# Second attention: scores of two quarters made together on the two row halves of TensorE's array, masked and maximised in one VectorE operation each

**Trace summary.** How to read it: one execution, slowest core, us unless ns; L and a number is a source line. 1 busy time by engine, 2 the same in 40 slices (tenths; PEclk the granted TensorE clock), 3 DMA queues, 4 the chain that set the end, 5 groups by cost and what they waited for, 6 DMA issues and landing times. The chain is left out here.

```text
span 823.8 us, 16196 instructions
## 1 busy us (share of the span) xinstructions
PE 691.5 (84%) x5215; PEld 536.4 (65%) x5215; DVE 565.8 (69%) x1179; ACT 508.5 (62%) x1161; POOL 326.8 (40%) x332
## 2 busy tenths in 40 slices
PE   4367667559999999995997999999999829999990
PEld 2245445437877888884785888888888616676760
DVE  7689899985688878767865467888878643333333
ACT  3677787627887888882554577777777504444440
POOL 3545566672203222201221343655665441323230
PEclk9856887857999999997998599999999959999996
DMA  4695444311577776504000002402110011111105
GB/s 121 147 222 129 85 93 103 60 21 44 141 149 150 149 149 128 136 1 138 3 1 0 10 5 85 148 13 70 45 48 19 15 39 35 41 43 43 42 22 153
DMA packets 121687, 62.63 MB, mean 76 GB/s; under 512 B 66051, under 2 KB 109958, under 8 KB 121489
## 3 DMA queue, kind: packets, MB, share of 16 engines
q1 hardware_dynamic: 117232, 56.44, 29.6%
q0 software_dynamic: 2272, 4.27, 1.4%
q10 hardware_dynamic: 2112, 1.05, 0.4%
HBM read 41.15 MB, written 19.99 MB: 74 GB/s over the span
## 5 line engine op out<-in xcount | busy, mean ns | idle before, releaser
L1017 DVE TENSOR_TENSOR b_in_lo<-b_inner,b_in_hi 128x512 fp32r<-128x512 f32 x128 | 97.2, 793 | 42.5 <-ACT b_in_hi L958 42.3
L970 ACT ACTIVATE b_inner<-b_up,b_b_now 128x512 f32<-128x512 f32 x128 | 87.7, 688 | 32.8 <-PE b_up L720 31.4
L608 POOL TENSOR_TENSOR a_prob<-a_expd,a_rtotal 128x1024 f32<-128x1024 f32 x32 | 75.7, 2366 | 52.8 <-DVE a_rtotal L522 52.8
L1785 ACT ACTIVATE f_expd<-f_s,f_negmax 128x128 f32<-128x128 f32 x256 | 90.4, 371 | 8.6 <-DVE f_negmax L1883 8.6
L2030 DVE TENSOR_TENSOR f_expd<-f_expd,f_t 128x512 f32<-128x512 f32 x39 | 26.8, 688 | 84.7 <-PE f_t L1739 84.7
L1609 PE MATMUL f_s<-kT,qT 64*128 64x128 f32 x512 | 78.4, 298 | 2.7 <-ACT f_expd L1785 2.7
L958 ACT ACTIVATE b_in_hi<-b_inner 128x512 fp32r<-128x512 f32 x128 | 79.9, 633 | 0.0
L1583 POOL DMA_INDIRECT expert_rows<-f_prob,f_val x39 | 38.3, 982 | 97.2 <-DVE f_prob L2037 97.2
L1609 PEld LDWEIGHTS f_s<-kT,qT 64*128 64x128 f32 x512 | 65.8, 199 | 13.4 <-issue 9.3
L519 DVE TENSOR_REDUCE a_total<-a_expd 128x64 f32<-128x1024 f32 x32 | 62.8, 1962 | 8.0 <-ACT a_expd L561 8.0
L1878 DVE COPY_PREDICATED_SCALAR f_s<-f_mask,f_fill 128x512 f32 x64 | 48.0, 750 | 27.1 <-issue 26.6
(11 more groups left out here) (251 smaller groups left out, 1795.5 us busy)
## 6 DMA issues: line engine op xcount, KB each, us to landing
b_gate_rows<-gate_rows SPq DMA_DIRECT2D x8, 1024.0 KB, 8.2
sorted_rows<-b_empty SPq DMA_DIRECT2D x11, 726.0 KB, 14.0
kn<-k_parts SPq DMA_DIRECT2D x16, 288.0 KB
qn<-q_parts SPq DMA_DIRECT2D x16, 288.0 KB
b_w<-in_W_dram SPq DMA_DIRECT2D x14, 256.0 KB, 7.6
f_val<-sorted_rows SPq DMA_DIRECT2D x39, 66.0 KB, 1.8
kT<-in_Wg_dram SPq DMA_DIRECT2D x1, 2048.0 KB, 8.1
qT<-in_Wu_dram SPq DMA_DIRECT2D x1, 2048.0 KB, 9.4
```

The lines of the kernel that those rows point to most:

```text
L608: g.tensor_tensor(prob[:, b, :, half * HT:half * HT + HT], expd[:, b, half, :, :], rtotal[:, half, :].unsqueeze(1).broadcast_to([P, H, HT] ...
L970: a.activation(inner[:, k % 2, c, :], up_ps[:, c, :], ACT.Gelu, bias=b1_now[:, b, c:c + 1]).then_inc(innered, 1)
L1017: v.tensor_tensor(in_lo[:, k % 2, c, :], inner[:, k % 2, c, :], in_hi[:, k % 2, c, :].bitcast(F32), ALU.subtract).then_inc(in_lo_done, 1)
L1785: ins = a.activation(expd[:, q, j, :], s_ps[:, q % 2, j, :], ACT.Exp, bias=negmax[:, q, j:j + 1], accum_out=total[:, q, j:j + 1])
```

**Starting point.**

| | before |
|---|---|
| median of 3 runs | 822.63 us (820.26 to 822.86) |
| profiled execution: time, span | 825.56 us, 823.8 us |
| busy over the span: TensorE, VectorE, ScalarE, GpSimd | 84%, 69%, 62%, 40% |
| chain that ended last: TensorE's share | 39% |
| of it on the scores, on transpositions, on the mix | 8%, 4%, 4% |

**Reference program.**

```python
def _L1_xattn_ref(Q, K, V, attnMask, wQ_w, wQ_b, wK_w, wK_b, wV_w, wV_b, wOut_w, wOut_b):
    B, S, D = (4, 256, 128)
    H, DK, DV = (16, 64, 64)
    N = Q.shape[0]
    q = (Q @ wQ_w.T + wQ_b).reshape(N, -1, H, DK).transpose(0, 2, 1, 3)
    k = (K @ wK_w.T + wK_b).reshape(N, -1, H, DK).transpose(0, 2, 1, 3)
    v = (V @ wV_w.T + wV_b).reshape(N, -1, H, DV).transpose(0, 2, 1, 3)
    scale = 1.0 / np.sqrt(DK).astype(np.float32)
    scores = jnp.einsum('bhqd,bhkd->bhqk', q, k) * scale
    scores = jnp.where(attnMask[:, None, :, :], jnp.float32(-10000.0), scores)
    attns = jax.nn.softmax(scores, axis=-1)
    out = jnp.einsum('bhqk,bhkd->bhqd', attns, v)
    out = out.transpose(0, 2, 1, 3).reshape(N, -1, DV * H)
    return out @ wOut_w.T + wOut_b
```

**Patch.** The scores of a half of a batch (two quarters) are made in one go: for every head index, a matmul on rows 0 to 63 and one on rows 64 to 127, into different banks. The scores now have four banks, one for each quarter; the transpositions and the mix have one each, so the waits before a transposition and before a mix are on the copy just before it. VectorE masks and maximises two quarters in one operation each. The exponentials, reciprocals, products, transpositions and copies stay one for each quarter and in their slots. In the experts' stage behind it the same eight banks are used under other names.

```diff
-        s_ps = ctx.enter_context(nc.psum_tensor("f_s", [P, 2, HQ, T], F32))
-        t_ps = ctx.enter_context(nc.psum_tensor("f_t", [P, 2, HQ, T], F32))
-        o_ps = ctx.enter_context(nc.psum_tensor("f_o", [P, 2, NC // 2, T], F32))
+        s_ps = ctx.enter_context(nc.psum_tensor("f_s", [P, 4, HQ, T], F32))
+        t_ps = ctx.enter_context(nc.psum_tensor("f_t", [P, HQ, T], F32))
+        o_ps = ctx.enter_context(nc.psum_tensor("f_o", [P, NC // 2, T], F32))
...
-                def scores(n, b, q):
-                    if not (n == 0 and q < 2):
-                        t.wait_ge(exped, n * NQ + (q - 1))
+                def scores(n, half):
+
+                    if n > 0:
+                        t.wait_ge(exped, n * NQ + 2 * half - 2)
                     cols = slice(n * T, n * T + T)
                     for j in range(HQ):
-                        m, rows = head(q, j) // 2, slice(q % 2 * DK, q % 2 * DK + DK)
-                        ins = t.matmul(s_ps[:, q % 2, j, :], qT[rows, m, cols], kT[rows, m, cols],
-                                       start=True, stop=True)
-                    ins.then_inc(scored, 1)
+                        m = head(2 * half, j) // 2
+                        for side in range(2):
+                            rows = slice(side * DK, side * DK + DK)
+                            ins = t.matmul(s_ps[:, 2 * half + side, j, :], qT[rows, m, cols], kT[rows, m, cols],
+                                           start=True, stop=True)
+                            if j == HQ - 1:
+                                ins.then_inc(scored, 1)
 
                 def turn(n, b, q):
                     t.wait_ge(probed, n * NQ + (q + 1))
-                    if not (n == 0 and q < 2):
-                        t.wait_ge(probTed, n * NQ + (q - 1))
+                    if not (n == 0 and q == 0):
+                        t.wait_ge(probTed, n * NQ + q)
                     for j in range(HQ):
-                        ins = t.transpose(t_ps[:, q % 2, j, :], probs[q][:, j, :], ident[:])
+                        ins = t.transpose(t_ps[:, j, :], probs[q][:, j, :], ident[:])
                     ins.then_inc(turned, 1)
...
-                    if n > 0:
-                        t.wait_ge(outTed, 2 * n + half - 1)
+                    if not (n == 0 and half == 0):
+                        t.wait_ge(outTed, 2 * n + half)
...
-                    if slot < SLOTS:
-                        scores(n, n % 2, q)
+                    if slot < SLOTS and q % 2 == 0:
+                        scores(n, q // 2)
...
-                def maximum(n, b, q):
-                    if q == 0:
+                def maximum(n, b, half):
+                    if half == 0:
                         batch.wait_loaded(v, n, b)
-                    v.wait_ge(scored, n * NQ + (q + 1))
+                    pair = slice(2 * half, 2 * half + 2)
+                    s_pair = s_ps[:, pair, :, :].rearrange("p q h t -> p (q h) t")
+                    v.wait_ge(scored, n * NQ + (2 * half + 2))
                     v.memset(tick[:], 0.0)
-                    v.copy_predicated(s_ps[:, q % 2, :, :], mask[:, b, :].unsqueeze(1).broadcast_to([P, HQ, T]),
-                                      fill[:].unsqueeze(2).broadcast_to([P, HQ, T])).then_inc(masked, 1)
-                    v.wait_ge(masked, n * NQ + (q + 1))
+                    v.copy_predicated(s_pair, mask[:, b, :].unsqueeze(1).broadcast_to([P, 2 * HQ, T]),
+                                      fill[:].unsqueeze(2).broadcast_to([P, 2 * HQ, T])).then_inc(masked, 2)
+                    v.wait_ge(masked, n * NQ + (2 * half + 2))
                     if n > 0:
-                        v.wait_ge(exped, (n - 1) * NQ + (q + 1))
-                    v.tensor_reduce(negmax[:, q, :], s_ps[:, q % 2, :, :], AX.X, ALU.max,
-                                    negate=True).then_inc(maxed, 1)
+                        v.wait_ge(exped, (n - 1) * NQ + (2 * half + 2))
+                    v.tensor_reduce(negmax[:, pair, :].rearrange("p q h -> p (q h)"), s_pair, AX.X, ALU.max,
+                                    negate=True).then_inc(maxed, 2)
...
-                    if slot < SLOTS:
-                        maximum(n, n % 2, q)
+                    if slot < SLOTS and q % 2 == 0:
+                        maximum(n, n % 2, q // 2)
```

More of the change, by code:

```diff
@@ L1420, in attend_and_mix_layer1 @@
         ysb = prob[:].rearrange("p b h t -> p (b h) t")
-        g_ps = s_ps[:].rearrange("p b h t -> p b (h t)")
-        u_ps = t_ps[:].rearrange("p b h t -> p b (h t)")
-        hT_ps, x_ps, y_ps = o_ps, r_ps, v_ps
+        g_ps = s_ps[:].rearrange("p b h t -> p b (h t)")[:, 0:2, :]
+        u_ps = s_ps[:].rearrange("p b h t -> p b (h t)")[:, 2:4, :]
+        hT_ps, x_ps, y_ps = [t_ps, o_ps], r_ps, v_ps
         w_flat = [kT[:].rearrange("p m t -> p (m t)"), qT[:].rearrange("p m t -> p (m t)")]
@@ L1630, in mix @@
                             h = head(2 * half + side, j)
-                            ins = t.matmul(o_ps[side * DK:side * DK + DK, half, j, :],
+                            ins = t.matmul(o_ps[side * DK:side * DK + DK, j, :],
                                            val[:, b, h * DK:h * DK + DK], probT[:, 2 * half + side, j, :],
@@ L1746, in turn_inner @@
                     for c in range(KF):
-                        ins = t.transpose(hT_ps[:, i % 2, c, :], inner[:, i % 2, c * P:c * P + P], ident[:])
+                        ins = t.transpose(hT_ps[i % 2][:, c, :], inner[:, i % 2, c * P:c * P + P], ident[:])
                     ins.then_inc(inner_turned, 1)
@@ L1784, in exponentials @@
                     for j in range(HQ):
-                        ins = a.activation(expd[:, q, j, :], s_ps[:, q % 2, j, :], ACT.Exp,
+                        ins = a.activation(expd[:, q, j, :], s_ps[:, q, j, :], ACT.Exp,
                                            bias=negmax[:, q, j:j + 1], accum_out=total[:, q, j:j + 1])
@@ L1792, in copy_turned @@
                         a.wait_ge(mixed, 2 * n + (q // 2 - 1))
-                    a.activation(probT[:, q, :, :], t_ps[:, q % 2, :, :], ACT.Copy).then_inc(probTed, 1)
+                    a.activation(probT[:, q, :, :], t_ps[:], ACT.Copy).then_inc(probTed, 1)
                 def copy_out(n, half):
@@ L1798, in copy_out @@
                         a.wait_ge(yed, n)
-                    a.activation(outT[:, half, :, :], o_ps[:, half, :, :], ACT.Copy).then_inc(outTed, 1)
+                    a.activation(outT[:, half, :, :], o_ps[:], ACT.Copy).then_inc(outTed, 1)
                 def copy_xn(s):
@@ L1845, in copy_inner @@
                         a.wait_ge(downed, i - 1)
-                    a.activation(innerT[:, i % 2, :, :], hT_ps[:, i % 2, :, :], ACT.Copy).then_inc(innerT_done, 1)
+                    a.activation(innerT[:, i % 2, :, :], hT_ps[i % 2][:], ACT.Copy).then_inc(innerT_done, 1)
                 a.wait_ge(yed, NB)
```

**Outcome.** New time over old: 1.026, so slower.

| | before | after |
|---|---|---|
| median | 821.44 us (813.82 to 822.86, 4 runs) | 841.86 us (837.46 to 843.42, 4 runs) |
| ratio of the times | | 1.026, 95% interval 1.018 to 1.034 |
| profiled execution: time, span | 825.56 us, 823.8 us | 837.46 us, 835.8 us |

The change makes the kernel 2.6% slower. In the trace of before TensorE ran at half the granted clock for about 24 us at the start of the stage (446 to 471 us), and that start is not the same in every trace: from 440 to 480 us the clock was 0.70 there and 0.91 in the kernel of before with single banks. The stretch from 480 to 640 us, where both kernels run steadily, is the better comparison.

A forecast was written before the change was run, and what follows sets the result against it. TensorE was taken to set the pace in the second attention. From 822.6 us, minus 35 for paired scores, plus 35 for the values wait, plus 6 for router arithmetic, gave 828 us, range 810 to 848.

The forecast's parts named there:

- TensorE sets the pace, and row halves overlap as column halves do.: Second attention: TensorE always busy; eight scores take about 1.1 us instead of 2.2, freeing at most 35 us.
- VectorE's chain grows to 3.6 us, and the values wait makes an idle of 2.2 us.: Second attention: values copy queues behind a pair's mask and maximum; TensorE's new idle eats the 2.2 us saved, +35 us.
- Router arithmetic adds 0.9 us in every second batch, 6 us in all.: Second attention: router arithmetic ahead of the longer mask delays the values copy again, some seven batches times 0.9 us.
- The single banks cost little.: Second attention: the single transposition and output banks have about a microsecond of slack and cost little.
- A lower granted clock is a further risk.: TensorE's clock, full while always busy, is lower in slices where it is busy six or seven tenths; no size given.
- The wait overlaps less than I add, 808 us.: Values wait overlaps more work; batches fall towards 11.7 us, bounded by VectorE and ScalarE, about 808 us; faster 0.32.

**Why the prediction was right, and which term it left out.**

**What happened, in one sum.** Ten steady batches of each trace, from the third output projection to the thirteenth, per batch in us:

| kernel | a batch | TensorE busy | TensorE idle | granted clock |
|---|---|---|---|---|
| before | 12.59 | 12.55 | 0.03 | 1.00 |
| changed | 14.26 | 11.69 | 2.57 | 0.89 |
| changed, but mask and maximum one quarter a slot | 11.71 | 10.43 | 1.28 | 1.00 |
| changed, but two quarter operations at the pair's place | 13.71 | 11.39 | 2.32 | 0.91 |
| changed, but the last reciprocal ahead of the pair operation | 15.31 | 12.53 | 2.78 | 0.83 |
| changed, with eight more transpositions in the wait | 13.17 | 11.27 | 1.91 | 1.00 |

Before, TensorE was busy all the time. Without the 2.2 us of scores saved it would be busy 10.4 us at full clock, as in the third row; it was busy 11.7, so 1.3 us are lost to the lower clock: 12.6 - 2.2 + 2.6 + 1.3 = 14.3. Sixteen such batches would make 27 us, more than the measured 20, since the start and the end of the stage are not steady.

The main cause of the 20 us is the VectorE half of the change. Masking and maximising two quarters ahead of the copy of the next values stops TensorE for up to 2.3 us in one piece and leaves it idle for 2.6 us a batch, which takes back what the paired scores save, and after such stops TensorE often runs part of the batch at 1.2 GHz. With VectorE back to one quarter a slot, and nothing else changed, the kernel took 802.0 us, 40 us less than the changed kernel and 2.3% under the kernel before. By the table those 40 us are in equal parts waits (2.6 us a batch fell to 1.3) and slower clock (1.3 us a batch fell to none).

**"TensorE sets the pace, and row halves overlap as column halves do."** Right: eight score matmuls take 1.16 us, as four did, and the saving is 2.2 us a batch. With the eight in the old order, four and four, the batches at full clock are 1.1 us longer (13.7 against 12.6 us).

**"VectorE's chain grows to 3.6 us, and the values wait makes an idle of 2.2 us."** Right in mechanism and size. The operations take 1.28 and 1.22 us for a pair, as forecast, and in a batch without the router's cast it is 3.5 us from the end of the second pair's scores to the second values. TensorE's idle in such batches is 2.0 to 2.1 us. Part of it shows as a wait for GpSimd's cut of the next context, which was not foreseen, but it isn't added to the rest: with the last reciprocal made earlier that wait was gone and the idle was 2.07 us, all of it for the copy.

**"Router arithmetic adds 0.9 us in every second batch, 6 us in all."** Right too: in the batches with the router's cast TensorE is idle for 3.0 to 3.4 us, where 2.2 + 0.9 = 3.1 was forecast; the mean is 2.6, forecast 2.6. The forecast's sum without a clock, 12.6 - 2.2 + 2.6 = 13.0 us a batch, is 6 us over the stage, and the three of the ten batches that had full clock throughout took 12.6 us, close to the 12.8 us that it gives for their kind.

**"The single banks cost little."** Right in the schedule it was said of: the kernel before with single banks was 1.003 (0.999 to 1.007) of itself. It may not hold for every order. With the values copy moved ahead of the pair operation the kernel took 835.7 us, only 6 us less, because the idle moved: 13.5 us of a 160 us stretch went to a new wait on the one transposition bank and 7.6 us more to the wait for GpSimd's cut. That two banks would have removed the first was not tried.

**"A lower granted clock is a further risk."** This is the step that was short: the clock was named, but with no price in the sum, which came to 828 us (828.6 before rounding). The measured 842 lies inside the range, 14 us above it. The clock fell from 1.00 to between 0.87 and 0.91 in the stage and cost 1.3 us a batch. With eight useless transpositions added in the wait it was 1.00 again and the kernel took 830.6 us, 11 us less with 0.9 us a batch of extra work; with twelve, 832.1 us. By the table the eight took 1.3 us of slow clock and 0.7 us of idle out of a batch and put 0.9 us of work in. The Trainium skill, "TensorE: Matmul & The Clock Gate", section What's actually happening, puts it that the array is throttled unless activity releases it; these runs agree in kind, with a clock of 1.00 where work was added and 0.89 without it.

**"The wait overlaps less than I add, 808 us."** That was for the whole change, and it did not come. A gain was there, but in a part of the change: 802 us, once VectorE's half was taken out.

**Fused operation or its place?** The two quarter operations, unfused but at the pair's place, gave 832.6 us: 9 us less than fused, 30 us more than one in each slot. So the place in the engine's order weighs most, and the later first result of a long operation adds to it. By the table both split about evenly between idle and slower clock: the place costs 1.0 + 1.0 us a batch, the fused operation 0.25 + 0.3 us.

**Left open.** Making the reciprocal of the last quarter ahead of the pair operation gave 854.1 us, 12 us more than the changed kernel. By the table 0.8 of the 1.05 us more a batch is slower clock and 0.2 us idle: the same waiting came in one piece instead of two, and every batch met the lower clock. What decides whether a stop is followed by the lower clock stays open, since the length of the stop alone does not: with the scores in the old order a stop of 2.35 us was followed by full speed, and in one batch of the changed kernel stops of 1.31 and 0.77 us were followed by half speed.

**What to carry to other kernels.**

Fusing two operations saves fixed time on an engine with slack (here 0.4 us of VectorE for each pair, 2.50 us against twice 0.75 + 0.69) and delays everything queued behind the fused one. Before fusing, look in that engine's order for what another engine waits for there (here a copy that frees the only bank), and keep that wait no longer than the work that covers it. And when an engine that was always busy gets a stop in each round, price the slower clock after it too, from rows at both levels (here 1.98 us for a mix instead of 1.09), not the stop alone.

**What the runs showed of the hardware that was not expected.**

- Stops of TensorE of only 2 us can be followed by the lower clock, and the same stop in two pieces need not be. With 2.07 us of waiting in one piece the mix behind it took 1.98 us instead of 1.09 and the batch 14.17 us; with 0.75 and 1.25 us, and the same work, the clock stayed full and the batch took 12.59 us.
- The length of one stop is no rule. In the kernel with the scores in the old order full speed followed a stop of 2.35 us (529.68 us: the mix 1.09 us); in the changed kernel half speed followed stops of 1.31 and 0.77 us (561.36 us: the first values 0.80 us instead of 0.50).
- Useless transpositions in a wait made the kernel faster, by 11 us of 842.
- Score matmuls on the two row halves overlap in part even when four are issued on one half and then four on the other: 1.64 us from start to the next instruction, where four alone take 1.09 us and eight interleaved 1.09 us.
